# Attention units placed between the QKV blocks by head group, and a finer up/down seam, in a two-layer transformer kernel on eight cores

## The edit

The column groups of the QKV weights come in the order v0 q0 k0 v1 q1 k1 v2 q2 k2 v3 q3 k3. An attention unit is now (head group, block); units 0 to 12 are issued between QKV blocks, six blocks apart from block 20 on: scores after block b, transposes of P after block b+4, values after block b+5. Units 12 (its second part) to 15 follow the projection. QKV blocks rotate through three PSUM banks instead of four, one bank holds rope transposes, and four hold one unit. The barrier is gone. All eight context tiles are kept in fp32 with a maximum of each head group taken in the unit; scaling, rounding and transposing of the tiles comes after the last units and inside the first blocks of the o projection. At the seam, the last maximum, its transposes and the reciprocal chain go by token halves, and the first 512 columns of the down projection are computed chunk by chunk over all eight tiles.

```diff
+    def kind(i):
+        return i // NTC % 3
+    def base(u):
+        return 24 * (u // 4) + 20 + 6 * (u % 4)
+    unit_at = {base(u): u for u in range(13)}
...
 # TensorE
-        e.drain().then_inc(S("end_pe"), 1)
-        fence_wait(e, 1)
+            for k in range(KD):
+                mm = e.matmul(pm[i % 3][:], actT[:, k, tc, :], wq2[w % 2][:, k * 512:(k + 1) * 512], ...)
+            if i and kind(i - 1):
+                turn_rope(rope_no(i - 1))
+            if i in unit_at:
+                at_scores(unit_at[i])
+            if i - 4 in unit_at:
+                at_turns(unit_at[i - 4])
+            if i - 5 in unit_at:
+                at_values(unit_at[i - 5])
+        for u in range(12, 16):
+            if u < 15:
+                at_scores(u + 1)
+            at_turns(u)
+            at_values(u)
+            if u in (13, 14):
+                turn_ctx(u - 13, 4 * (u - 13))
...
 # o projection
-            if i == 4:
-                for t in (6, 7):
-                    turn_ctx(t, 2 * (t - 6))
+            if i == 0:
+                turn_ctx(2, 0)
...
+            if i < 5:
+                turn_ctx(i + 3, 2 if i % 2 == 0 else 0)
...
 # seam and first down columns, TensorE
-        for c in range(8):
-            e.wait_ge(S("svq_v"), 4 * c + 4)
+        for p in range(DN_K):
+            c = p // 4
+            e.wait_ge(S("svq_v"), p + 1)
             e.wait_ge(S("dn_quant"), c + 1)
             for tc in range(NTC):
-                mm = dn_block(0, c, tc)
+                mm = e.matmul(pm[tc][:], svT[:, 31 - p, tc, :], wqd[c][:, p % 4 * 512:(p % 4 + 1) * 512], ...)
...
 # ScalarE
-            if w < 11 and tc in (0, 1, 3, 4):
-                round_unit(4 * (w + 1) + (0, 1, 3, 4).index(tc))
+            if w < 11 and tc in (0, 2, 4, 5):
+                round_unit(4 * (w + 1) + (0, 2, 4, 5).index(tc))
+            for half in range(2):
+                if i - 1 - 2 * half in unit_at:
+                    at_exp(unit_at[i - 1 - 2 * half], half)
...
 # VectorE
+            C(red(mcx[:, 2 * b:2 * b + 2, g], ctx[:, b, g, :, :], ALU.max, absval=True))   # in at_ctx(u)
...
+            if i in unit_at:
+                at_max(unit_at[i])
+            if i - 4 in unit_at:
+                at_turned(unit_at[i - 4])
+            if i - 5 in unit_at:
+                at_ctx(unit_at[i - 5])
...
+        for u in range(12, 16):
...
+            if u < 14:
+                ctx_scale(u - 12)
+            if u == 14:
+                ctx_scale(2)
...
+        for th in range(2):
+            tt(svmax[:, h], svmax[:, h], cbc[:, h], ALU.max).then_inc(S("up_max"), 1)
+        for th in range(2):
+            e.wait_ge(S("up_maxT"), th + 1)
+            ...
```

More of the change, by code:

```diff
@@ L134, in build_program, with v_no, rope_no, oring @@
     lnc = [[scol() for _ in range(11)] for _ in range(NTC)]
-    qT, kT = tview(32, 16), tview(64, 16)
-    vS = PV(96, 128, 8 * D, BF16).rearrange("p (t f) -> p t f", t=8)
+    vS = [PV(96 + 8 * g, 128, 4096, BF16).rearrange("p (t c) -> p t c", t=8) for g in range(4)]
+    qk = PV(32, 128, 32768, BF16).rearrange("p (b g s h t c) -> p b g s h t c", b=4, g=4, s=2, h=4, t=2)
+    ctx = PV(32, 128, 16384, F32).rearrange("p (b g i c) -> p b g i c", b=4, g=4, i=2)
     qring = [PV(128 + 8 * i, 128, 2048, F32) for i in range(3)]
     wq2 = [PV(152 + 16 * i, 128, 8192, BF16) for i in range(2)]
-    qscr = PV(184, 128, 2048, BF16)
-    ropeA, ropeB = PV(188, 128, 512, F32), PV(190, 128, 512, F32)
-    ropeQ = [PV(192 + i, 128, 512, BF16) for i in range(2)]
-    a_q = scol(8)
[L145 to L148, removed]
+    qscr = PV(104, 128, 2048, BF16)
+    ropeA, ropeB = PV(187, 128, 512, F32), PV(189, 128, 512, F32)
+    ropeQ = [PV(191 + i, 128, 512, BF16) for i in range(2)]
+    ropeT = pm[3].bitcast(BF16)
+    def kind(i):
+        return i // NTC % 3
+    def v_no(i):
+        return 8 * (i // 24) + i % NTC
+    def rope_no(i):
+        return 16 * (i // 24) + 8 * (kind(i) - 1) + i % NTC
+    def base(u):
+        return 24 * (u // 4) + 20 + 6 * (u % 4)
+    unit_at = {base(u): u for u in range(13)}
+    def oring(r):
+        return PV((112, 120)[r % 2] if r < 16 else (96, 120)[r % 2], 128, 2048, F32)
+    a_q = scol(8)
+    Pb = [PV(184, 128, 1536, BF16), PV(112, 128, 1536, BF16)]
+    PTb = [PV(193, 128, 1536, BF16), PV(115, 128, 1536, BF16)]
+    ctxq_b = [PV(176, 128, D, BF16), PV(187, 128, D, BF16)]
+    mcx = scol(32).rearrange("p (t g) -> p t g", t=8)
+    def second(u):
+        return int(u >= 12 and u % 2)
+    def at_bank(u):
+        return 0 if second(u) else 4
     inv_sctx = scol(8)
@@ L157, in build_program @@
     ost = [PV(96 + 8 * i, 128, 2048, F32) for i in range(2)]
-    wo2 = [PV(o, 128, 8192, BF16) for o in (180, 140, 156, 180)]
+    wo2 = [PV(o, 128, 8192, BF16) for o in (128, 144, 160, 180)]
     obank = (5, 7, 4, 6)
@@ L307, in gpsimd @@
         for r in range(24):
[L308 to L317, removed]
+            if r >= 2 and r % 2 == 0:
+                e.wait_ge(S("mean_abs"), 48 + r // 2)
+            elif r >= 2:
+                e.wait_ge(S("dn_part"), r // 2)
+            if r == 16:
+                e.wait_ge(S("at_pv"), 8)
+            e.dma_start(out=oring(r), in_=wo_u[r] if r < 16 else wdn_u[r - 16]).then_inc(S("om_ld%d" % (r % 2)), 16)
         for tc in range(NTC):
+            e.wait_ge(S("ctx_b"), 2 * (tc // 2) + 2)
             e.dma_start(out=y1_t(tc), in_=x_in[tc * 128:(tc + 1) * 128, :]).then_inc(S("tile_ld%d" % tc), 16)
@@ L405, in tensor @@
         mean_total(0, pq)
[L407 to L426, removed]
@@ L427, in tensor, with turn_rope @@
-        e.drain().then_inc(S("end_pe"), 1)
-        fence_wait(e, 1)
-        def at_scores(u):
[L432 to L439, removed]
+        def turn_rope(r):
+            e.wait_ge(S("ropeQ"), r + 1)
+            e.wait_ge(S("tr_cp"), 16 + r)
+            for j in range(4):
+                tr = e.transpose(ropeT[:, j * 128:(j + 1) * 128], ropeQ[r % 2][:, j * 128:(j + 1) * 128], identb)
+            tr.then_inc(S("tr"), 1)
@@ L440, in at_scores @@
+        def at_scores(u):
+            g, b = u // 4, u % 4
+            e.wait_ge(S("tr_cp"), 16 + 16 * g + 8 + 2 * b + 2)
+            if u == 13:
+                e.wait_ge(S("qk_ev"), 64)
+                e.wait_ge(S("tr_cp"), 80)
+            elif u:
+                e.wait_ge(S("at_ev"), 2 * u if u < 13 else 2 * (u - 1))
+            if u == 15:
+                e.wait_ge(S("ctx_cp"), 2)
+            sb = at_bank(u)
             e.matmul(pm[sb][:], identb, mask0.unsqueeze(1).broadcast_to([128, 4, 128]), start=True, stop=False)
@@ L447, in at_scores, with at_turns @@
                 for hh in range(2):
-                    h = 4 * g + 2 * p + hh
-                    mm = e.matmul(pm[sb + 1 + p][:, hh * 256:(hh + 1) * 256], qT[:, h, t1, :],
-                                  kT[:, h, t0:t0 + 2, :].rearrange("p t c -> p (t c)"), start=False, stop=hh == 1)
+                    h = 2 * p + hh
+                    mm = e.matmul(pm[sb + 1 + p][:, hh * 256:(hh + 1) * 256], qk[:, b, g, 0, h, 1, :],
+                                  qk[:, b, g, 1, h, :, :].rearrange("p t c -> p (t c)"), start=False, stop=hh == 1)
             mm.then_inc(S("at_s"), 1)
[L453 to L456, removed]
+        def at_turns(u):
+            sb, P = at_bank(u), Pb[second(u)]
             t_p0, t_p1 = pm[sb].bitcast(BF16), pm[sb + 1].bitcast(BF16)
@@ L489, in turn_ctx @@
                 tr.then_inc(S("ctx_tr"), 1)
-        at_scores(0)
-        for u in range(16):
+        e.wait_ge(S("tr_cp"), 16)
+        for i in range(96):
+            w, tc = i // NTC, i % NTC
+            if tc == 0:
+                e.wait_ge(S("qk_quant"), 4 * (w + 1))
+            if i >= 3 and kind(i - 3):
+                e.wait_ge(S("qk_ev"), rope_no(i - 3) + 1)
+            elif i >= 3:
+                e.wait_ge(S("v_ev"), v_no(i - 3) + 1)
+            for k in range(KD):
+                mm = e.matmul(pm[i % 3][:], actT[:, k, tc, :], wq2[w % 2][:, k * 512:(k + 1) * 512],
+                              start=k == 0, stop=k == KD - 1)
+            mm.then_inc(S("qk_mm"), 1)
+            if i and kind(i - 1):
+                turn_rope(rope_no(i - 1))
+            if i in unit_at:
+                if unit_at[i] == 6:
+                    e.wait_ge(S("at_ev"), 12)
+                    mean_total(1, pm[7])
+                at_scores(unit_at[i])
[3 more added lines that the diff above has]
+                at_values(unit_at[i - 5])
+        turn_rope(63)
+        for u in range(12, 16):
             if u < 15:
                 at_scores(u + 1)
+            at_turns(u)
             at_values(u)
-            if ctx_turned(u) is not None:
-                turn_ctx(ctx_turned(u), 3 * (u % 2))
+            if u in (13, 14):
+                turn_ctx(u - 13, 4 * (u - 13))
         def rms_turn(tc):
@@ L518, in tensor @@
             if w == 0:
[L519 removed]
+                e.wait_ge(S("ctx_cp"), max(4, 2 * (tc + 1)))
```

(175 more changed lines are left out.)

141 lines of the change are left out of this document (49 added, 92 removed).

## The program it belongs to

```python
x = L0_attn_x                                   # (4, 2048, 2048) fp32
def _act_quant(x):                              # per token
    scale = 127.0 / maximum(max(abs(x), axis=-1, keepdims=True), 1e-05)
    return clip(round(x * scale), -128, 127) / scale
def _weight_quant(w):                           # per matrix, ternary
    scale = 1.0 / maximum(mean(abs(w)), 1e-05)
    return clip(round(w * scale), -1, 1) / scale
def _L0_attn_ref(x, ...):                       # NH = 16 heads of 128, 8 blocks of 256 tokens
    qkv = bitlinear(rmsnorm(x, attn_norm_w), qkv_w)      # 2048 -> 6144
    q, k = apply_rope(q), apply_rope(k)
    scores = einsum("bnhqd,bnhkd->bnhqk", qb, kb) * HD ** -0.5   # inside a block of 256
    attn = softmax(where(causal, min, scores)); ctx = attn @ vb
    x1 = x + bitlinear(ctx, o_w)
    gate, val = split(rmsnorm(x1, ffn_norm_w) @ ffn_up_w.T)      # 4096 each
    return x1 + bitlinear(silu(gate) * val, ffn_down_w)
x = x + _L0_attn_ref(_layernorm(x), ...)
x = x + _L0_ffn_ref(_layernorm(x), w_gate_up, w_proj)            # group-wise ternary, 2048 -> 2 x 8192 -> 2048
```

## Where the time went without the edit

| | us |
|---|---|
| time, median of 3 runs | 3066.82 (3063.87 to 3066.95) |
| the profiled execution | 3068.68 |
| its span, slowest core (the cores: 3055.4 to 3067.0) | 3067.0 |
| TensorE matmul busy | 2775.1 (90%) |
| VectorE busy | 1715.1 (56%) |
| ScalarE busy | 1686.6 (55%) |
| share of the chain that ended last: TensorE, VectorE, DMA | 86%, 5%, 5% |

### Its profile

How to read it: one execution, slowest core, us unless ns; L and a number is a source line. 1 busy time by engine, 2 the same in 40 slices (tenths; PEclk the granted TensorE clock), 3 DMA queues, 4 the chain that set the end, 5 groups by cost and what they waited for, 6 DMA issues and landing times.

```text
span 3067.0 us, 43250 instructions; the slowest of 8 cores (3055.4 to 3067.0 us)
## 1 busy us (share of the span) xinstructions
PE 2775.1 (90%) x15814; PEld 1403.1 (46%) x15814; DVE 1715.1 (56%) x2382; ACT 1686.6 (55%) x1621; POOL 113.9 (4%) x198
## 2 busy tenths in 40 slices
PE   0039999669999999799989999999999999999999
PEld 0024444444444444344445555555555555555554
DVE  5757760576423112461656666666666666555655
ACT  5678886367411441456656666666666665444443
POOL 0000000000011000010000000000000000000000
PEclk9999999769999999899999999999999999999999
DMA  9977762028299995465533333333333334444442
GB/s 310 332 247 235 246 206 96 15 64 281 42 188 220 224 205 76 130 192 191 204 127 138 133 131 136 138 138 138 132 131 136 138 138 152 165 167 163 161 169 96
DMA packets 79583, 500.83 MB, mean 163 GB/s; under 512 B 10256, under 2 KB 11536, under 8 KB 25872
## 3 DMA queue, kind: packets, MB, share of 16 engines
q1 hardware_dynamic: 53488, 370.14, 35.3%
q0 software_dynamic: 25888, 127.94, 17.1%
HBM read 506.43 MB, written 25.17 MB: 173 GB/s over the span
## 4 chain that ended last, share of the span: by engine, by line
PE 86%; DVE 5%; DMA 5%; issue 3%; ACT 1%; SPq 0%; DVEq 0%; ACTq 0%; POOLq 0%
PE pm L645 29%; PE pm L536 14%; PE pm L700 14%; PE pm L417 11%; PE pm L597 6%; PE pm L576 5%; DMA arena<-wq_u 4%; PE pm L523 4%; DVE arena L998 2%; DVE arena L1001 1%; DVE arena L995 1%; PE pm L386 0%; PE pm L690 0%; PE pm L478 0%; ACT arena L716 0%
## 5 line engine op out<-in xcount | busy, mean ns | idle before, releaser
L998 DVE TENSOR_TENSOR arena<-arena 128x2048 bf16<-128x2048 bf16 (+5 forms) x826 | 877.3, 1069 | 95.5 <-DVE arena L998 45.1
L645 PE MATMUL pm<-arena 128*128 128x512 bf16 x4096 | 910.1, 380 | 4.7 <-DVE arena L1369 2.1
L911 ACT ACTIVATE arena<-arena 128x2048 bf16<-128x2048 f32 x192 | 366.6, 1909 | 558.6 <-DVE arena L998 558.4
L645 PEld LDWEIGHTS pm<-arena 128*128 128x128 bf16 x4096 | 396.5, 98 | 461.8 <-issue 12.0
L700 PE MATMUL pm<-arena 128*128 128x512 bf16 x2048 | 452.5, 379 | 0.2 <-issue 0.2
L536 PE MATMUL pm<-arena 128*128 128x512 bf16 x2048 | 442.6, 379 | 0.0
L998 DVE TENSOR_TENSOR arena<-arena,pm 128x512 f32<-128x512 f32 (+1 forms) x350 | 221.6, 681 | 341.9 <-PE pm L536 337.3
L914 ACT ACTIVATE arena<-arena 128x2048 bf16<-128x2048 f32 x192 | 366.6, 1910 | 63.7 <-PE pm L645 37.1
L417 PE MATMUL pm<-arena 128*128 128x512 bf16 x1536 | 344.7, 381 | 10.1 <-DVE arena L995 10.1
L536 PEld LDWEIGHTS pm<-arena 128*128 128x128 bf16 x2048 | 200.2, 98 | 240.9
L700 PEld LDWEIGHTS pm<-arena 128*128 128x128 bf16 x2048 | 198.4, 98 | 227.6 <-issue 0.9
(11 more groups left out here) (118 smaller groups left out, 1711.6 us busy)
## 6 DMA issues: line engine op xcount, KB each, us to landing
arena<-wgu_u SPq DMA_DIRECT2D x128, 1024.0 KB, 4.8
arena<-wq_u SPq DMA_DIRECT2D x88, 1024.0 KB, 10.7
arena<-wpr_u SPq DMA_DIRECT2D x64, 1024.0 KB, 4.8
arena<-wdn_u SPq DMA_DIRECT2D x56, 1024.0 KB, 7.3
arena<-wup_u POOLq DMA_DIRECT2D x64, 512.0 KB, 7.5
arena<-x POOLq DMA_DIRECT2D x24, 1024.0 KB, 12.8
arena<-wo_u POOLq DMA_DIRECT2D x16, 1024.0 KB, 8.3
arena<-wo_u SPq DMA_DIRECT2D x16, 1024.0 KB, 5.6
```

Source lines behind the costliest of these rows:

```text
L645: mm = e.matmul(pm[o % 5][:], kc(wqg[u % 3])[:, k, :], zT[th][:, k, :, :].rearrange("p t c -> p (t c)"), start=k == 0, stop=k == KD - 1)
L911: e.activation(out=wab[n % 2], in_=stg[n % 2], func=AF.Abs).then_inc(S("tw_abs"), 1)
L998: return e.tensor_tensor(out=out, in0=a, in1=b, op=op)
```

## On the chip

The edit saved 1.6% of the run time.

The changed kernel took 3015.4 and 3016.9 us where the kernel before took 3063.9 to 3067.0: ratio 0.9841, 95% interval 0.9823 to 0.9859, about 49 us less. The forecast was 3006 us, range 2988 to 3028. Executions in which the cores of one die ran at a lower granted clock are left out of every number here, and the profile of the last experiment is read on a core of the undisturbed die.

What follows compares the result with a forecast made beforehand. Engines waiting on each other bound the attention, TensorE the QKV projection, VectorE the first down columns. Attention's net 55 us plus the seam's 9 us gave 64 us; forecast 3006 us, a little cautious, range 2988 to 3028 us.

Steps and rivals of the forecast that it cites:

- The forecast's mechanism for this part: Attention between QKV and o projections: engines wait in turn for 150 us; 13 units hidden in QKV leave only TensorE work.
- Its four terms: Attention stage of 150 us: 37 us unit work, 6 us stalls, 45 us last units, 7 us back; net gain 55 us.
- The cost in the projection: QKV projection: 13 units add 37 us of TensorE work at full clock and 6 us of stalls.
- The feared stall: QKV projection: in-order ScalarE delays rope copies, 6 us more TensorE stall per unit, 78 us, giving 3080 us; chance slower 0.03.
- The rest of the attention: Behind the QKV projection: last four units with scaling of four tiles, about 11 us each, 45 us.
- The time given back in the o projection: First o blocks: six tiles' transposes and scalings, in the attention before, cost 7 us there.
- the seam term: Up to down projection: token halves save about 4 us, chunk-wise matmuls about 5 us; gain 9 us, minus little.

Runs made afterwards that it cites:

- the last experiment: Changed kernel with the end of the first down column group cleared (residual of tiles 0 to 3 in free space, adds earlier): 3007.0 to 3007.9 us, ratio 0.9812.

## Looking back

### Why the prediction came out as it did

**The main cause of the gain** is that TensorE works on projection blocks while an attention unit waits on VectorE and ScalarE. Twelve units and the start of the thirteenth left a stage in which the engines took turns (150.2 us for 16 units, TensorE 79.5 of 130 us busy at a clock of 0.65) and cost 42.7 us where TensorE was the limit; 50.8 us of the stage are left. With the units put back behind the projection and all else of the change kept, the kernel took 3084.8 us, slower than the 3066.8 of the kernel before. The forecast's mechanism for this part was right. Its four terms for it left 55 us of gain; measured are 46 us, as the paragraphs below account for. That TensorE's clock was low in that stage is a smaller cause: with it raised there by unused matmuls, from 0.67 to 0.81, the kernel before gained 7.5 us.

**The cost in the projection** was forecast as 37 us of TensorE work and 6 us of stalls. Measured: 35.4 us more busy time (383.9 against 348.5) and 7.4 us idle. Reading a unit's work at full clock from busy time times granted clock gave the right size. The Trainium skill, page "TensorE: Matmul & The Clock Gate", section "Wait — 56ns, not 53.3ns?", gives start-to-start times for 512 columns of 426.7 ns at the low and 215.7 ns at the high clock; here a projection block of 16 starts 3.45 us before the transposes behind it (475.27 to 478.72 us), 216 ns each, which agrees with the second figure.

**The feared stall** of 6 us more in every unit, from ScalarE in order behind its weight rounding, did not come: the longest wait for an exp in the projection was 1.5 us, three of them in all, with ScalarE 291 of 391 us busy.

**The rest of the attention** was forecast at 45 us and took 50.8; the o projection started at 646 us, not 640. In it TensorE waited 8.9 us for three context tiles to be rounded on ScalarE (3.8, 3.8 and 1.3); the first two stood there behind the eight exps of a unit.

**The time given back in the o projection** was forecast at 7 us and was 10.2. Four parts of it are rows: the first block ran at a mean granted clock of 0.66 (5.3 instead of 3.6 us), five single tiles are turned between blocks instead of one pair (4.5 instead of 1.8), one of them is awaited (0.5), and the ninth block waits 3.7 us for a clip of its weights, late on VectorE behind the scaling of the last tiles and the adds of the first blocks. That makes 8.6 us.

**The step that failed is the seam**, from the up to the down projection. The forecast was that taking the last maximum by token halves saves 4 us ahead of the down projection, and that computing its first column group chunk by chunk starts and ends it 5 us earlier, 9 us in all. With this part alone changed, the ratio was 1.0009 (0.9994 to 1.0024): nothing. The gap between the projections did shrink, from 23.8 to 16.3 us, and the first column group also ended earlier (76 instead of 83 us after the last up matmul). But the second group needs the adds of the first group's results, and the first of these adds hardly moved: it starts 80.8 to 84.8 us after the last up matmul in the kernel before (median 81.2) and 78.3 to 81.8 us in the changed kernel (median 80.8). Timeline of DVE in the changed kernel, where L1055 in its second row is the clips of the next weights and L1408 the adds:

```profile
1292.39 1.05 DVE L1054 TENSOR_SCALAR arena<-arena 128x1 f32<-128x1 f32 x8
1293.62 4.30 DVE L1055 TENSOR_SCALAR arena<-arena 128x2048 bf16<-128x2048 bf16 x7 [0.17 <-DVE arena L1054]
1300.37 5.36 DVE L1408 SCALAR_TENSOR_TENSOR arena<-pm,arena 128x512 f32<-128x512 f32 x8 [2.44 <-DMA arena<-x_hbm]
```

After the last quantized chunk (1292.5 us, 73 us after the last up matmul; 75 us in the kernel before) VectorE clips seven pieces of weights and then waits for the residual of tile 0, which lands over that very chunk's space and so can't be asked for sooner; its transfer runs from 1293.0 to 1300.3 us. In the old order the last 32 matmuls go tile by tile, four for each, so tile 0 is finished 6 us before tile 7 (28 matmuls of 216 ns), and TensorE is still busy with the others while VectorE gets to it: seven of eight cores had no wait ahead of the second group, the slowest one 2.6 us. In the chunk-wise order all tiles finish within the last eight matmuls, 1.7 us, and 3.2 to 6.6 us lie open on every core (5.5 on the slowest). When four tiles' residuals were put elsewhere and the adds placed ahead of most clips, that wait went: the second group started 5.3 us earlier, and the kernel took 3007.0 to 3007.9 us instead of 3013.5 to 3018.0. So the seam did hold most of the 9 us (from the last up matmul to the first transposes of the next norm, late in the down projection, 224.5 us instead of 231.3 on the cores that had no wait before), but only with the adds moved too. The Trainium skill, page "Perfetto Trace Analysis", section "Optimizing Scalar/DVE Operations", says that where these engines are not saturated but cause bubbles on others, breaking up instructions may let work complete sooner; the trace agrees for the bubble (23.8 to 16.3 us) and not for the time, which the next meeting point set.

So the terms were 43 + 45 + 7 us of cost where 42.7 + 50.8 + 10.2 were measured, and 9 us of seam where there were none that the time shows: 64 us of gain, put down as 61, where 49 were measured, 3006 against 3015 to 3017 us. The time lies inside the range because the range reached 22 us upwards, not because the seam term held. What the interplay of both parts does beyond their sum can't be told: with the attention alone the ratio was 0.9849, with both 0.9841.

### What to carry to other kernels

Where engines take turns on small pieces and TensorE is idle and slow, place the pieces between blocks of a stage that TensorE limits, with whole blocks between one piece's steps; the cost here was the pieces' TensorE time at full clock, 35 us, plus 7 us of waits, for 99 us less behind that stage. A shorter gap is worth only what still stands at the next point where the same engines meet: before counting it, look at what VectorE and the transfers do just behind the piece that ends sooner. Compare such a point on all cores: only the slowest core of the kernel before waited there, and by it alone the seam seems to gain 4 us. An order that finishes all outputs together takes away the cover that finishing them one by one gave to their evacuation.

### What the runs showed of the hardware that was not expected

Adding work can shorten a stage. With 96 matmuls more in it, whose output is unused, the attention of the kernel before went from a granted clock of 0.67 to 0.81 and the kernel from 3065.1 to 3057.6 us; where the clock reached 1.00 a unit took 6.6 to 7.0 us instead of 8.2. With the units put behind the projection the same stage ran at 0.62.
